# Score matmuls of two heads on the two row halves of the array, instead of one matmul over all 128 partitions

## The edit

The queries lose their zero block, and each matmul of T and S reads the 64 partitions of one head. A T unit is now the two heads `hp` of one half `e`, in two matmuls of 256 columns in place of one of 512. When an S unit follows a T unit, the two halves of each are emitted in turn (T, S, T, S), and `s_plan` orders the S units so that theirs is the other partition half. The exponentials keep their shape, with another order of heads in the ring. The causal mask is added by two matmuls of 64 rows (`sel64`) in place of one of 128, and part d's maxima by `pick` on one half. Clearing of the zero blocks in SBUF and DRAM goes away. The core of the diff:

```diff
-        mask_qk = sb("mask_qk", [P, P], BF16)
-        mask_kq = sb("mask_kq", [P, P], BF16)
+        sel64 = sb("sel64", [P, 2, P], BF16)
+        mask_qk = sb("mask_qk", [P, 2, P], BF16)
+        mask_kq = sb("mask_kq", [P, 2, P], BF16)
...
-        qst, qss = (arenaA[:, lo:lo + 2048].bitcast(BF16).rearrange("p (g j e n) -> p g j e n", g=QUADS, j=2, e=2)
+        qst, qss = (arenaA[:, lo:lo + 1024].bitcast(BF16).rearrange("p (g j n) -> p g j n", g=QUADS, j=2)
                     for lo in (4096, 6144))
...
-        qx_d = scratch("qx_d", [H, ROWSM, TOK], BF16)
-        qs_d = scratch("qs_d", [H, ROWSM, TOK], BF16)
+        qx_d = scratch("qx_d", [H, ROWS, TOK], BF16)
+        qs_d = scratch("qs_d", [H, ROWS, TOK], BF16)
...
+        def s_plan(c):
+            order, at = [], {(True, 0): 0, (True, 1): 0, (False, 0): 0, (False, 1): 0}
+            k = 0
+            for i in range(c.NT):
+                while k < (i + 1) * c.NS // c.NT:
+                    e, own = 1 - i % 2, k >= 16 * c.cross
+                    if at[(own, e)] == (2 if own else 8):
+                        e = 1 - e
+                    r = at[(own, e)]
+                    at[(own, e)] += 1
+                    order.append((e, r, None, None) if own else (e, r // 4, r // 2 % 2, r % 2))
+                    k += 1
+            return order
+
+        def s_part(c, k):
+
+            return c.s_order[k]
+
         def attn_pe(pe, c):
             s = c.at
 
-            def s_unit(b, g, k):
+            def s_half(b, g, k, m):
 
                 idx_c = g * c.NS + k
-                if k == 0:
+                if k == 0 and m == 0:
                     pe.wait_ge(s.kq_loaded[g], lin(b, 16 * c.nkq, 16 * c.nkq))
-                if not (isinstance(b, int) and b == 0 and idx_c < 2):
+                if m == 0 and not (isinstance(b, int) and b == 0 and idx_c < 2):
                     pe.wait_ge(s.s_free, lin(b, QUADS * c.NS, idx_c - 1))
                 bk = 2 * (idx_c % 2)
-                if c.cross and k < 16:
-                    j, qt, half = k // 4, k // 2 % 2, k % 2
-                    e, hp = j % 2, j // 2
-                    for m in range(2):
-                        k0 = SSTART[2 * half + m]
-                        last = pe.matmul(psum[:, bk + m, 0:SC], qst[:, g, hp, e, qt * P:(qt + 1) * P],
-                                         kst[:, g, hp, k0:k0 + SC], start=True, stop=True)
-                else:
-                    j = k - 16 * c.cross
-                    e, hp = j % 2, j // 2
-                    ps = psum[:, bk, :]
-                    pe.matmul(ps[:, 0:P], qss[:, g, hp, e, 0:P], kss[:, g, hp, 0:P], start=True, stop=False,
+                e, hp, qt, half = s_part(c, k)
+                rows, half64 = slice(64 * e, 64 * e + ROWS), slice(64 * e, 64 * e + 64)
+                ps = psum[:, bk, :]
+                if half is not None:
+                    k0 = SSTART[2 * half + m]
+                    last = pe.matmul(psum[:, bk + m, 0:SC], qst[rows, g, hp, qt * P:(qt + 1) * P],
+                                     kst[rows, g, hp, k0:k0 + SC], start=True, stop=True)
+                elif m == 0:
+                    pe.matmul(ps[:, 0:P], qss[rows, g, hp, 0:P], kss[rows, g, hp, 0:P], start=True, stop=False,
                               skip_group_check=True)
-                    pe.matmul(ps[:, 0:P], ident16[:, :], mask_qk[:, :], start=False, stop=True, skip_group_check=True)
-                    pe.matmul(ps[:, P:3 * P], qss[:, g, hp, e, P:T], kss[:, g, hp, :], start=True, stop=False,
+                    for h in range(2):
+                        pe.matmul(ps[:, 0:P], sel64[half64, h, :], mask_qk[half64, h, :], start=False, stop=(h == 1),
+                                  skip_group_check=True)
+                else:
+                    pe.matmul(ps[:, P:3 * P], qss[rows, g, hp, P:T], kss[rows, g, hp, :], start=True, stop=False,
                               skip_group_check=True)
-                    last = pe.matmul(ps[:, 2 * P:3 * P], ident16[:, :], mask_qk[:, :], start=False, stop=True,
-                                     skip_group_check=True)
-                last.then_inc(s.s_filled, 1)
-
-            def t_unit(b, g, u, hp):
-
-
-                idx_c = g * c.NT + 2 * u + hp
-                if u == 0 and hp == 0:
+                    for h in range(2):
+                        last = pe.matmul(ps[:, 2 * P:3 * P], sel64[half64, h, :], mask_qk[half64, h, :], start=False,
+                                         stop=(h == 1), skip_group_check=True)
+                if m:
+                    last.then_inc(s.s_filled, 1)
+
+            def t_half(b, g, u, e, hp):
+
+                idx_c = g * c.NT + 2 * u + e
+                if u == 0 and e == 0 and hp == 0:
                     if c.cross:
                         pe.wait_ge(s.m_loaded[g], lin(b, 16 * c.nm, 16 * c.nm))
                     elif isinstance(b, int) and b == 0 and g == 0:
                         pe.wait_ge(s.misc_done, 1)
                     else:
                         pe.wait_ge(s.misc_done, misc_index(*((b, g - 1) if g else (b - 1, 3)), "Mb") + 1)
-                if not (isinstance(b, int) and b == 0 and idx_c < 2):
+                if hp == 0 and not (isinstance(b, int) and b == 0 and idx_c < 2):
                     pe.wait_ge(s.p_ready, lin(b, QUADS * c.NT, idx_c - 1))
                 own, t, m, n = seg(c, u)
-                ps = psum[0:m, 4 + idx_c % 2, 0:2 * n].rearrange("p (e q) -> p e q", e=2)
+                half64 = slice(64 * e, 64 * e + 64)
+                ps = psum[0:m, 4 + idx_c % 2, 0:2 * n].rearrange("p (j q) -> p j q", j=2)
                 if own is not None:
-                    pe.matmul(ps, kss[:, g, hp, own * P:(own + 1) * P], qss[:, g, hp, :, own * P:T], start=True, stop=False,
-                              skip_group_check=True)
-                    last = pe.matmul(ps[:, :, 0:P], ident16[:, :], mask_kq[:, :].unsqueeze(1).to_broadcast([P, 2, P]),
-                                     start=False, stop=bool(c.cross), skip_group_check=True)
+                    rows = slice(64 * e, 64 * e + (ROWSM if c.cross else ROWS))
+                    pe.matmul(ps[:, hp, :], kss[rows, g, hp, own * P:(own + 1) * P], qss[rows, g, hp, own * P:T],
+                              start=(hp == 0), stop=False, skip_group_check=True)
+                    for h in range(2):
+                        last = pe.matmul(ps[:, hp, 0:P], sel64[half64, h, :], mask_kq[half64, h, :], start=False,
+                                         stop=bool(c.cross) and hp == 1 and h == 1, skip_group_check=True)
                     if not c.cross:
-                        for e in range(2):
-                            last = pe.matmul(ps[:, e, :], pick[:, hp, e, :], mrow[:, g % 2, own * P:T], start=False,
-                                             stop=(e == 1), skip_group_check=True)
-                else:
-                    last = pe.matmul(ps, kst[:, g, hp, t * P:t * P + m], qst[:, g, hp, :, :], start=True, stop=True)
-                last.then_inc(s.t_filled, 1)
+                        last = pe.matmul(ps[:, hp, :], pick[half64, hp, e, :], mrow[half64, g % 2, own * P:T],
+                                         start=False, stop=(hp == 1), skip_group_check=True)
+                else:
+                    rows = slice(64 * e, 64 * e + ROWSM)
+                    last = pe.matmul(ps[:, hp, :], kst[rows, g, hp, t * P:t * P + m], qst[rows, g, hp, :],
+                                     start=True, stop=True)
+                if hp:
+                    last.then_inc(s.t_filled, 1)
 
...
                 for j in range(4):
+                    je = j % 2 * 2 + j // 2
                     if own is not None:
                         o0 = T * c.cross + own * P
-                        last = pe.matmul(psum[32 * j:32 * j + VC, 6, o0:o0 + n], vs[:, g % 2, own, j, :], pr[:, j, 0:n],
+                        last = pe.matmul(psum[32 * j:32 * j + VC, 6, o0:o0 + n], vs[:, g % 2, own, j, :], pr[:, je, 0:n],
                                          start=(own == 0), stop=(own == 1), skip_group_check=True)
                     else:
-                        last = pe.matmul(psum[32 * j:32 * j + VC, 6, 0:T], vq[0:m, g % 2, t, j, :], pr[0:m, j, :],
+                        last = pe.matmul(psum[32 * j:32 * j + VC, 6, 0:T], vq[0:m, g % 2, t, j, :], pr[0:m, je, :],
                                          start=(t == 0), stop=(t == KT - 1), skip_group_check=True)
...
             def emit(b, g, events=None):
-                for ev in events or timeline(c, b, g):
+                evs = events or timeline(c, b, g)
+                for n, ev in enumerate(evs):
                     kind = ev[0]
                     if kind == "T":
-                        t_unit(b, g, ev[1], ev[2])
+                        beside = n + 1 < len(evs) and evs[n + 1][0] == "S"
+                        for half in range(2):
```

(86 more changed lines are left out.)

## The computation

```python
q, k, v = heads(x @ Wq + bq), heads(x @ Wk + bk), heads(x @ Wv + bv)
att = einsum('bhqd,bhkd->bhqk', q, k) / sqrt(8)
att = where(causal, att, -inf)                     # parts a and d
y = einsum('bhqk,bhkd->bhqd', softmax(att), v)
qc, kc, vc = heads(x @ Wcq + bcq), heads(ctx @ Wck + bck), heads(ctx @ Wcv + bcv)
attc = einsum('bhqd,bhkd->bhqk', qc, kc) / sqrt(8) # parts a and c, 256 x 1601
y = y + einsum('bhqk,bhkd->bhqd', softmax(attc), vc)
```

## Where the time went without the edit

| | |
|---|---|
| median of three runs | 5109.12 us (5107.27 to 5116.19) |
| profiled execution: time, span | 5107.27 us, 5107.3 us |
| mean granted TensorE clock | 0.944 |
| PE busy | 4566.1 us, 89% |
| DVE busy | 3444.5 us, 67% |
| ACT busy | 2879.8 us, 56% |
| POOL busy | 194.2 us, 4% |
| DMA | 286.87 MB, 21.5% of 16 engines |

### One profiled run, no edit

How to read it: one execution, slowest core, us unless ns; L and a number is a source line. 1 busy time by engine, 2 the same in 40 slices (tenths; PEclk the granted TensorE clock), 3 DMA queues, 4 the chain that set the end, 5 groups by cost and what they waited for, 6 DMA issues and landing times. The chain is left out here.

```text
span 5107.3 us, 109896 instructions
## 1 busy us (share of the span) xinstructions
PE 4566.1 (89%) x35272; PEld 2458.4 (48%) x35780; DVE 3444.5 (67%) x6196; ACT 2879.8 (56%) x5320; POOL 194.2 (4%) x446
## 2 busy tenths in 40 slices
PE   3879999999999997999967899999999966996999
PEld 1523333333333335888845233333333324665998
DVE  6567777777777774555564888888888868774322
ACT  3636666666666674333335577777777752442554
POOL 3000000000000000000000000000000000000000
PEclk8979999999999997999978899999999988996999
DMA  5922111211221111000029212122221203111000
GB/s 182 283 70 51 45 44 45 51 45 45 45 50 46 39 35 50 1 0 0 0 63 302 55 42 47 41 49 45 46 47 41 47 28 120 41 40 50 1 0 17
DMA packets 272463, 286.87 MB, mean 56 GB/s; under 512 B 24612, under 2 KB 212728, under 8 KB 271224
## 3 DMA queue, kind: packets, MB, share of 16 engines
q1 hardware_dynamic: 272216, 283.20, 21.5%
HBM read 173.62 MB, written 108.31 MB: 55 GB/s over the span
## 5 line engine op out<-in xcount | busy, mean ns | idle before, releaser
L831 ACT ACTIVATE arenaA<-psum 128x512 f32<-128x512 f32 (+2 forms) x3840 | 2081.3, 581 | 1055.5 <-PE psum L739 846.6
L862 DVE TENSOR_REDUCE mp<-psum 128x1 f32<-128x802 f32 x2048 | 2004.3, 990 | 549.7 <-PE psum L699 532.3
L699 PE MATMUL psum<-kst,arenaA 128*128 128x401 bf16 x4096 | 1069.9, 344 | 76.9 <-DMA kss<-ks_d 24.7
L739 PE MATMUL psum<-arenaA,kst 128*128 128x512 bf16 (+1 forms) x2947 | 1065.0, 388 | 60.9 <-issue 55.3
L757 PE MATMUL psum<-arenaA,arenaB 128*32 128x256 f32 x13312 | 1071.2, 394 | 13.3 <-ACT osb L841 7.6
L739 PEld LDWEIGHTS psum<-arenaA,kst 128*128 128x128 bf16 (+1 forms) x3328 | 292.0, 99 | 776.9 <-ACT arenaA L831 609.3
L699 PEld LDWEIGHTS psum<-kst,arenaA 128*128 128x128 bf16 x4096 | 402.3, 99 | 411.2 <-issue 63.4
L1242 PEld LDWEIGHTS psum<-arenaA,arenaB 128*128 128x128 f32 x4096 | 537.1, 191 | 45.4 <-ACT arenaB L1301 1.6
L1242 PE MATMUL psum<-arenaA,arenaB 128*128 (+1 forms) x4096 | 540.7, 275 | 0.9 <-ACT arenaB L1301 0.8
L757 PEld LDWEIGHTS psum<-arenaA,arenaB 128*32 128x32 f32 x13312 | 262.9, 108 | 572.4 <-issue 426.7
L1367 DVE SCALAR_TENSOR_TENSOR arenaB<-psum,stat,arenaB 128x512 f32<-128x512 f32 x256 | 191.7, 749 | 281.5 <-ACT arenaB L1296 273.3
(11 more groups left out here) (168 smaller groups left out, 4214.0 us busy)
## 6 DMA issues: line engine op xcount, KB each, us to landing
kx_d<-arenaB SPq DMA_DIRECT2D x96, 400.2 KB
kst<-kx_d SPq DMA_DIRECT2D x256, 150.1 KB
kst<-kx_d SPq DMA_DIRECT2D x256, 100.1 KB
vx_d<-arenaB SPq DMA_DIRECT2D x32, 768.0 KB
arenaB<-vx_d SPq DMA_DIRECT2D x32, 768.0 KB
arenaA<-qx_d SPq DMA_DIRECT2D x256, 51.0 KB
arenaA<-qs_d SPq DMA_DIRECT2D x256, 51.0 KB
arenaB<-in_ctxT SPq DMA_DIRECT2D x32, 400.2 KB, 5.3
```

The costliest lines, as they stand in the source:

```text
L699: last = pe.matmul(psum[:, bk + m, 0:SC], qst[:, g, hp, e, qt * P:(qt + 1) * P], kst[:, g, hp, k0:k0 + SC], start=True, stop=True)
L739: last = pe.matmul(ps, kst[:, g, hp, t * P:t * P + m], qst[:, g, hp, :, :], start=True, stop=True)
L831: act.activation(p_ring[0:m, grp % 4, 2 * hp:2 * hp + 2, 0:n], psum[0:m, 4 + idx_c % 2, 0:2 * n].rearrange("p (e q) -> p e q", e=2), ACT.E ...
L862: dve.tensor_reduce(mp[:, g % 2, half, qt, je:je + 1], psum[:, bk:bk + 2, 0:SC], AX.XY, ALU.max)\
```

## Measured

The kernel now needs 4.8% more time.

The changed kernel takes 5396.6 us (median of four runs, 5330.09 to 5435.18) against 5110.65 us of the kernel before, a ratio of 1.0478 with a 95% interval of 1.0426 to 1.053. All ratios in this document leave out executions that took over 1.5% longer than the fastest of their kernel, here 5411.51 and 5435.18 us. The times of the four go with the clock that each was granted: 5330.09 us at a mean of 0.828, 5381.68 at 0.819, 5411.51 at 0.813, 5435.18 at 0.807. The profiled execution is that of 5381.68 us, with a span of 5380.0 us. The forecast was 4800 us.

The account below looks back on a forecast made before the run. TensorE was taken to bound both long attention stages; overlap 370 us, self-attention units 10 and dropped clearing 5, less a fifth, save about 310 us: 4800 us, range 4670 to 4980, 8 times in 10.

Parts of the forecast that it names:

- The halves run at the same time: Cross S units, 2048 with a T beside them: T with its S takes 0.40 us, not 0.58, 370 us in all.
- About 310 us saved: Whole kernel: the saving left after a fifth of the gain is taken away, giving 4800 us.
- VectorE takes a part of the gain: Part c: VectorE would be 95% busy with 14% less time, seldom reached; a fifth of the gain taken away.
- At nearly full clock: Parts a and c: TensorE busy 747 of 800 and 638 of 650 us, at nearly full clock.
- The halves don't overlap, 5220 us: Every T costs two passes, some 0.03 us for each of about 3300, plus masks; slower by over 0.2%: chance 0.09.

## Afterwards

### Why the prediction was wrong

**The main cause.** The change gave TensorE's loop over part c more instructions, 774 weight loads a turn, each with a matmul, in place of 670. That loop had run without a pause; now it loads instructions at every turn, and TensorE stops for 1.4 to 3.4 us. Part a's loop had such pauses in both kernels. Each pause in parts a and c was followed by a stretch at 1.2 GHz, which lasted 20 to 123 us in the changed kernel, where the kernel before had needed 3 to 10 us. With TensorE's loop written out as straight code, and its matmuls and their order unaltered, the pauses were gone and the changed kernel took 4742.8 us, where with the loop it had taken 5396.6.

**The sum of it.** The profiled execution of the changed kernel took 5381.68 us, that of the straight one 4743.99: 638 us less. Part a fell from 1622.0 to 1427.6 us and part c from 1600.2 to 1162.4, which is 632 of them. The changed kernel had 26 pauses (40 us in part a, 36 in part c). Without the pauses, 416 us of part a's loop and 876 us of part c's ran at 1.2 GHz. ScalarE began 7.92 exponentials per 10 us at 1.2 GHz and 13.79 at 2.4 in part a, 8.35 and 14.35 in part c. So the low stretches lost 416 x (1 - 7.92/13.79) = 177 us and 876 x (1 - 8.35/14.35) = 366 us. With the pauses that is 619 us. The kernel before lost only 86 us in the same way (5107.7 us beside the straight runs, 5021.9 with straight code).

**"The halves run at the same time": right.** It was forecast that a T and its S would take 0.40 us in place of 0.58; at full clock the trace shows 0.40. Most of the gain in part c is the overlap's, but not all: the same 62 exponentials of a sequence took 48.5 us in the kernel before, 46.6 with T and S put on the same half, where no two can run at once, and 42.7 with the overlap. Where the first 1.9 us come from wasn't tested.

**"About 310 us saved": right for the work, not for the kernel.** Between the two kernels with straight code the change is worth 5021.9 - 4742.8 = 279 us. In the middle of part c a sequence took 82.5 us before and 71.7 after, 10.8 us less; 64 S units of 0.18 us had promised 11.5. In part a it was 9.4 us less. Over 16 sequences of each that is an estimate of 323 us at full clock; the slow start of the clock in both parts takes back 43 of it (the first sequence took 112.9 us in place of 87.8 in part a, 89.9 in place of 71.7 in part c).

**"VectorE takes a part of the gain": busy about as forecast, but not what cost the gain.** VectorE was put at 95% of part c and blamed for a fifth of the gain. With straight code it was busy for 983 of 1080 us, 91%, while TensorE was busy for 1079.9, and part c's middle kept 10.8 of the 11.5 us. What was lost was lost mostly elsewhere, in part a and at the start of both parts.

**"At nearly full clock": this is the step that failed.** The forecast took TensorE to run parts a and c at nearly full clock after the change too, and so put the loss by the clock at nothing. The clock was read once, from the kernel before, and carried over as if it were a property of the chip. It was a property of code without pauses in part c and of a quick return of the clock in part a. In the changed kernel 650 us of part c had a mean of 0.71 where it had been 1.00, and the part took 1600 us in place of 1311. One sign stood in the profile, the clock of 0.97 in part a beside 1.00 in part c, and one in the diff, which doubled T's matmuls and added mask matmuls inside a loop body. The forecast priced these as matmuls, not as instructions to be loaded.

**"The halves don't overlap, 5220 us": the wrong way to the other side.** This was the forecast's strongest rival, with a small price for each T in the second pass. The halves did overlap. With T and S put on the same half the kernel took 5705.14 us, again by the clock (0.817): part d alone, at 1.2 GHz from end to end, took 635.9 us in place of 301.5. At full clock the price didn't show (46.6 us against 48.5, as above).

**What stays open.** Why the clock comes back so late. After pauses alike, the kernel before and the one with its S units cut short, both on full rows, needed 3.4 to 10.2 us in part a. Half-row matmuls without overlap needed 20.5 to 64.9 us in part c and 6.8 to 177.5 in part a. So the rows filled seem to play a part, but aren't all of it: a matmul of 128 rows added ahead of each T made the stretches longer (up to 1396 us with 256 columns, 2075 with 128), and in part d the same half-row matmuls were back at full clock 41 us after the fall with overlap and never in 734 us without. That the pause is the loading of instructions rests on four signs: it is marked as issue, the instruction queue had 30 packets in a stretch of part c that had none before, part a of the kernel before has both the packets and the pauses, and the pause goes with the loop. That the length of the body decides is argued from three bodies: 670 weight loads a turn and no pause, 774 and 838 with one. No run varied the length alone.

### What to carry to other kernels

Count a change in instructions of a hardware loop, not only in engine time: look in the trace of the kernel before whether the loop turns without a pause, and whether it loads instructions at all. Look at the granted clock of each stage first, and at what the engine did just before it fell; a pause can cost ten times its length (366 us behind 36 us of pauses in part c). When the clock moved, compare the kernels in stretches at the same clock before judging the mechanism, and write the loop out before giving up a change that is good at full clock.

### What the runs showed of the hardware

A pause of TensorE of 1.4 to 3.5 us took the clock to 1.2 GHz each time, in 13 turns of part a in both kernels and in 13 of part c in the changed one. The Trainium skill, "TensorE: Matmul & The Clock Gate", Part 1, says that "the default state is throttled, and activity releases the throttle". The falls agree with it. The rises agree only in the kernel before (3.4 to 10.2 us after the fall): the changed kernel showed TensorE busy without a gap over 1.2 us for up to 122 us at 1.2 GHz, and the one with 256 columns added ahead of each T was busy for 1385 of 1400 us at a mean of 0.51, so here a busy TensorE in the profile was not enough. Once the clock was back, half-row matmuls held it: 1.00 over 1080 us of part c with straight code.

The straight code ran without a pause over 1.2 us in 1250 us of part a and 1080 us of part c, though its instructions were being loaded all the while (29 packets in 340 us, against 30 in 342 with the loop). So it isn't loading as such that stops TensorE; the pause came only where the loop turned.
